# Weight differences, down-scale products and one clearing on VectorE instead of GpSimd, and the second norm and gate tiles scheduled one to two slots sooner

## The chip, the cores and the metric

The kernel runs on one core of a Trainium2 chip. The metric is the device time of one execution in microseconds. TensorE (PE), VectorE (DVE), ScalarE (ACT), GpSimd (Pool) and SyncE (SP, which issues most transfers here) each work through a queue of their own, in order, and wait for each other by semaphores.

## The reference

One transformer layer, pre-norm, on x of 4 x 512 x 256 in bf16, 16 heads of 16, without learned norm weights:

```python
x = x + attention(layernorm(x))          # causal, qkv = x @ W_qkv + b_qkv, softmax, @ W_out + b_out
def _qlinear(x, wq, scale):              # the feed-forward weights are int32, 256 x 704
    W = (wq.astype(jnp.float32) - ZERO_POINT) * scale[:, None]
    return jnp.einsum('bsd,hd->bsh', x, W)
gate = jax.nn.silu(_qlinear(h, wq_gate, s_gate))     # h = layernorm(x), float32 from here on
x = x + _qlinear(gate * _qlinear(h, wq_up, s_up), wq_down, s_down)
```

## The kernel before

**Units and slots.** The work of attention is cut into N = 64 units: a batch (four), four heads, and one tile of 128 queries. A batch has 16 units in two halves of 8. In the first half query tiles 0 and 3 alternate, in the second 1 and 2, so a unit covers 1, 4, 2 or 3 tiles of keys: its scores are 128 x 4 x (128 to 512), and its even units are the shorter ones. Every engine runs a loop `for n in range(LAST)` over slots. In slot n it does its step for unit n minus a lag: TensorE the scores of unit n (`scores`, L706), ScalarE their copy to SBUF (`scores_to_sbuf`, L357), DVE the row maximum and its subtraction for unit n - 2 (`maximum` L513, `subtract_max` L541), ScalarE the exponentials of unit n - 3 (`exponentials` L367), DVE the row sums, their reciprocals and the division for unit n - 5 (`sum_exponentials` L548, `invert_sum`, `divide_by_sum` L562), SP the transposition by DMA of the divided unit n - 5 (`transpose_probs` L244, 4 to 16 blocks of 128 x 128, into a ring of XQ = 4), and TensorE the products with V for unit n - `LAG_PV` (`head_products` L730). There is no other scheduler: the order within a slot is the order of the statements in the loop, and slots of different engines meet only at semaphores.

**Around the units.** The projections of the next batch (`QKV_SLOT`), and for each half c of 8 units a chain with a table of slots (`HALF_SLOT`, counted from 8c): `heads_out` (ScalarE copies the half's outputs), `OT` (TensorE transposes them), `W` (output projection), `res` (two slots of DVE: bias and residual, then the second norm, with a power on Pool, `deviation` L288), `FT` (transposition), `gate` (six slots, one tile of 128 hidden units each), `down` (six slots), `y` (the last addition on DVE and the store). `OT`, `W`, `FT` and the projections share one PSUM bank, each waits for ScalarE's copy of the one before (`x_read`).

**A gate tile** has three steps: `gate_up` on TensorE (L745, 12 matmuls of 256 columns) in slot n, `gate_tanh` on ScalarE (L371) in slot n + 1, and `gate` and `hidden` on DVE (L571, L578) in slot n + `LAG_GATE` = n + 2. `down` (L759) follows three slots behind `gate_up`. Two banks and two buffers serve the tiles. DVE's slot begins

```python
if has_new:
    maximum(new, 1)
...
if gu:
    gate(*gu)
if has_old:
    sum_exponentials(old)
```

where `maximum(new, 1)` issues nothing for units of one or two key tiles.

**The weights.** ScalarE turns the int32 weights to fp32 in slot 0 and casts them to bf16 in three parts in slots 1, 4 and 7 (`whole_weights` L379); between the casts Pool takes the cast part off the fp32 rest (`rests` L293, slots 1 and 4, two instructions of 128 x 1408 each). In slot 8 Pool multiplies the down weights with `s_down` (`scale_down` L298). Ahead of its loop Pool clears both buffers of `k_alone` (L314, L316, 128 x 4096 fp32 each), the second one for batch 1.

Of the kernel before, what the change touches and what calls it, by code (L numbers as in the profile page):

```python
# [5 lines left out]
def preln_attention_ffn(nc, x, w_qkv, b_qk, b_v, w_out, b_out, wq_gate, wq_up, wq_down, s_gate, s_gate_rest,  # L6
# [8 lines left out]
    f32, bf16, i32 = mybir.dt.float32, mybir.dt.bfloat16, mybir.dt.int32  # L15
    ALU, ACT, AX = mybir.AluOpType, mybir.ActivationFunctionType, mybir.AxisListType

    B, S, D = x.shape
# [3 lines left out]
    P = 128  # L22
# [6 lines left out]
    N = B * U  # L29
# [20 lines left out]
    XBLOCKS = 16  # L50


    LAG_MAX, LAG_EXP, LAG_SUM, LAG_PV = 2, 3, 5, 7
    LAST = N + LAG_PV + 17

    def unit(m):

# [8 lines left out]
    for m in range(N):  # L66
# [2 lines left out]

    QK = (("K0", 1, 0, 2, D), ("Q0", 0, 0, 0, 0), ("K1", 1, 1, 3, D + P), ("Q1", 0, 1, 1, P))  # L70
    QKV = ["XT", "K0", "Q0", "K1", "Q1", "V0", "V1"]
    QKV_SLOT = {"XT": 2, "K0": 4, "Q0": 5, "K1": 6, "Q1": 9, "V0": 10, "V1": 12}
    NORM1_SLOT = 0
    HALF_SLOT = {"heads_out": LAG_PV + 7, "OT": LAG_PV + 8, "W": LAG_PV + 9, "res": LAG_PV + 10, "FT": LAG_PV + 12,
                 "gate": LAG_PV + 13, "down": LAG_PV + 16, "y": LAG_PV + 23}
    LAG_GATE = 2
    MIX = [(-1, name, 0) for name in QKV]
    MIX += sorted([(U * b + QKV_SLOT[name], name, b + 1) for b in range(B - 1) for name in QKV] +
                  [(UH * c + HALF_SLOT[name], name, c) for c in range(C) for name in ("OT", "W", "FT")])
    USE = {(name, at): k for k, (_, name, at) in enumerate(MIX)}  # L80

    def mix_at(n):
        return [(name, at) for slot, name, at in MIX if slot == n]

    def half_at(n, name, steps=1):

        for c in range(C):
            k = n - UH * c - HALF_SLOT[name]
            if 0 <= k < steps:
                return c, k  # L90
        return None

    with ExitStack() as ctx:
# [192 lines left out]
        @block.gpsimd  # L286
        def _(pool):
            def deviation(n_sems, k, tiles, t0):  # L288
                pool.wait_ge(n_sems["eps"], k + 1)
                pool.tensor_tensor(dev[:, t0:t0 + tiles], veps[:, t0:t0 + tiles], half[:, 0:tiles],  # L290
                                   ALU.pow).then_inc(n_sems["dev"], 1)

            def rests(part):  # L293
                for j, (rest, w) in enumerate(((wg_f, wg), (wu_f, wu))):
                    pool.wait_ge(w_whole, 2 * (part + 1) + j + 1)
                    pool.tensor_tensor(rest, rest, w[:, part, :, :], ALU.subtract).then_inc(w_rest, 1)

            def scale_down():  # L298
                pool.wait_ge(wd_whole, 2)
                pool.wait_ge(scales, 16 * 5)  # L300
                pool.tensor_tensor(wd[:, 0:HT - 1, :], wd[:, 0:HT - 1, :],
                                   sdown[:, :].unsqueeze(1).to_broadcast([P, HT - 1, D]), ALU.mult).then_inc(wd_ready, 1)
                pool.tensor_tensor(wd[0:HP[-1], HT - 1, :], wd[0:HP[-1], HT - 1, :], sdown[0:HP[-1], :],
                                   ALU.mult).then_inc(wd_ready, 1)

            pool.memset(half[:, :], 0.5).then_inc(blank, 1)
            pool.memset(ident[:, :], 0.0).then_inc(blank, 1)
            pool.memset(mask[:, :, :], 0.0).then_inc(blank, 1)
            pool.wait_ge(blank, 3)
            pool.affine_select(out=ident[:, :], in_=ident[:, :], compare_op=ALU.not_equal, fill=1.0, base=0,  # L310
                               pattern=[[-1, P]], channel_multiplier=1).then_inc(consts, 1)
            pool.affine_select(out=mask[:, :, :], in_=mask[:, :, :], compare_op=ALU.is_ge, fill=MASKED, base=0,
                               pattern=[[0, GH], [-1, P]], channel_multiplier=1).then_inc(consts, 1)
            pool.memset(k_alone[:, 0, :, :].rearrange("p h s -> p (h s)").bitcast(f32), 0.0).then_inc(zeroed, 1)  # L314
            deviation(n1, 0, QT, 0)
            pool.memset(k_alone[:, 1, :, :].rearrange("p h s -> p (h s)").bitcast(f32), 0.0).then_inc(zeroed, 1)  # L316
            for n in range(LAST):
                b, r = divmod(n, U)
                if b < B - 1 and r == NORM1_SLOT + 1:
                    deviation(n1, b + 1, QT, QT * (b + 1))  # L320
                if half_at(n, "res", 2) and half_at(n, "res", 2)[1] == 1:
                    c = half_at(n, "res", 2)[0]
                    deviation(n2, c, HQ, B * QT + HQ * c)
                if n == 1:
                    rests(0)
                if n == 4:
                    rests(1)
                if n == 8:
                    scale_down()

        @block.scalar
        def _(act):
# [74 lines left out]
            for n in range(LAST):  # L407
                if n < N:
                    scores_to_sbuf(n)
                for name, at in mix_at(n):  # L410
                    mix_out(name, at)
                if half_at(n - 1, "gate", HT):
                    gate_tanh(*half_at(n - 1, "gate", HT))
                if 0 <= n - LAG_EXP < N:
                    exponentials(n - LAG_EXP)
                if half_at(n, "heads_out"):
                    heads_out(half_at(n, "heads_out")[0])
                whole_weights(n)

        @block.vector  # L420
        def _(dve):
# [156 lines left out]
            def hidden(c, t):  # L578
# [3 lines left out]
                                               both[0:HP[t], t:t + 1], gate_up_bank(c, t)[0:HP[t], 1, :], ALU.mult,  # L582
                                               ALU.mult).then_inc(hid_ready, 1)

            def finish(c):
                b, i = divmod(c, 2)
                lo, hi = QT * b + TILES[i][0], QT * b + TILES[i][1]
                dve.wait_ge(y_ready, c + 1)
                if c >= 2:
                    dve.wait_ge(stored[c % 2], 16 * (c // 2))  # L590
                nc.vector.tensor_tensor(y_out[:, c % 2, :, :], ps_y[:, :, :], x_sb[:, lo:hi + 1:hi - lo, :],
                                        ALU.add).then_inc(y_done, 1)

            dve.wait_ge(in_x0, 16)
            for phase in range(6):
                first_norm(0, phase)
            dve.wait_ge(in_bias, 16 * 3)
            for name in QKV[1:]:
                bias_projection(name, 0)
# [10 lines left out]
            for n in range(LAST):  # L610
                b, r = divmod(n, U)
                new, old = n - LAG_MAX, n - LAG_SUM
                has_new, has_old = 0 <= new < N, 0 <= old < N
                norm1 = r - NORM1_SLOT if b < B - 1 and NORM1_SLOT <= r < NORM1_SLOT + 2 else None
                res = half_at(n, "res", 2)
                gu = half_at(n - LAG_GATE, "gate", HT)
                if has_new:
                    maximum(new, 1)
                if norm1 is not None:
                    first_norm(b + 1, 3 * norm1)  # L620
                if res:
                    add_bias_out(res[0]) if res[1] == 0 else second_norm(res[0], 2)
# [5 lines that stand above are left out]
                    maximum(new, 2)  # L628
                if norm1 is not None:
                    first_norm(b + 1, 3 * norm1 + 1)  # L630
                if res:
                    add_residual(res[0]) if res[1] == 0 else second_norm(res[0], 3)
                if gu:
                    hidden(*gu)
                if has_old:
                    invert_sum(old)
                if has_new:
                    maximum(new, 3)
                for name, at in mix_at(n - 1):
                    if name in QKV[1:] and n > 0:  # L640
                        bias_projection(name, at)
                if res:
                    second_norm(res[0], 0 if res[1] == 0 else 4)
                if has_old:
                    divide_by_sum(old, (0, 1))
                if has_new:
                    maximum(new, 4)
                if half_at(n, "y"):
                    finish(half_at(n, "y")[0])
                if norm1 is not None:  # L650
                    first_norm(b + 1, 3 * norm1 + 2)
                if res:
                    second_norm(res[0], 1 if res[1] == 0 else 5)
                if has_old:
                    divide_by_sum(old, (2, 3))
                if has_new:
                    subtract_max(new)

        @block.tensor
        def _(pe):  # L660
# [120 lines left out]
            for n in range(LAST):  # L781
                if n < N:
                    scores(n)
                for name, at in mix_at(n):
                    mix_in(name, at)
                if 0 <= n - LAG_PV < N:
                    head_products(n - LAG_PV)
                if half_at(n, "gate", HT):
                    gate_up(*half_at(n, "gate", HT))
                if half_at(n, "down", HT):  # L790
                    down(*half_at(n, "down", HT))
# [45 lines left out]
```

## Time and profile before

| | us |
|---|---|
| median of 3 runs | 380.31 (380.01 to 382.79) |
| profiled execution | 380.05 |
| its span, first to last instruction | 378.2 |
| DVE busy | 347.0 |
| TensorE busy / weight loads | 252.5 / 176.9 |
| ScalarE busy | 225.6 |
| Pool busy | 34.8 |
| mean granted TensorE clock, of full | 0.808 |

The time of the profiled execution is the span and 1.85 us around it. Busy is the time in which an engine has an instruction in progress, also where that instruction is held up inside. An idle time is put down to the instruction or transfer that ended it.

### The profile page before, as it was taken

Reading aid. Unit: us, or ns where it says so; the run is one execution under the profiler, and the core shown is the slowest. Engines: PE = TensorE matmul, PEld = TensorE weight load, DVE = VectorE, ACT = ScalarE, POOL = GpSimd, SP = SyncE. Lnnn points to the kernel's source line nnn. Section 1 sums busy time; section 2 is a strip of 40 time slices with the busy share of each in tenths; the row PEclk is TensorE's granted clock in tenths of the full one; section 3 lists DMA queues with packets and bytes.
Section 4 is the critical chain, followed back from the end, with each engine's and each line's share of the span. In section 5 each row is a group of like instructions: output and inputs, shape, how many; then the busy total and the mean of one; then the engine's idle time right before and its main releaser. Section 6 shows DMA issues by size and latency. Waiting matters only on the chain.

```text
span 378.2 us, 6549 instructions
## 1 busy us (share of the span) xinstructions
PE 252.5 (67%) x2048; PEld 176.9 (47%) x2064; DVE 347.0 (92%) x1620; ACT 225.6 (60%) x359; POOL 34.8 (9%) x29
## 2 busy tenths in 40 slices
PE   0553525746258697587676776897868786677996
PEld 0221213433135565365444664665546554555874
DVE  5489999999999999999999999999999999995642
ACT  1387778766377767654766763858468665621320
POOL 8125630000100000002000000000000000000000
PEclk9986556555558998878998996889669986988999
DMA  7610034543363544442343435451535155526000
GB/s 190 237 25 0 14 71 65 104 85 70 65 76 63 83 79 71 84 100 42 49 93 70 91 57 87 89 109 35 94 69 111 22 91 96 107 43 127 0 29 28
DMA packets 93155, 28.55 MB, mean 75 GB/s; under 512 B 85888, under 2 KB 92608, under 8 KB 93120
## 3 DMA queue, kind: packets, MB, share of 16 engines
q1 hardware_dynamic: 92096, 27.87, 37.8%
q10 hardware_dynamic: 1024, 0.27, 0.3%
q8 instruction: 16, 0.26, 0.3%
q14 instruction: 19, 0.16, 0.2%
HBM read 4.00 MB, written 2.10 MB: 16 GB/s over the span
## 4 chain that ended last, share of the span: by engine, by line
DVE 86%; PE 9%; DMA 2%; ACT 1%; issue 1%; POOL 1%; DVEq 0%
DVE folded_sum L554 16%; DVE probs L545 15%; DVE probs L567 15%; DVE top L539 6%; DVE fold_b L534 5%; DVE fold_c L537 4%; PE ps_f L755 4%; DVE hid L581 4%; DVE gated L575 3%; PE ps_y L768 3%; DVE xn L453 3%; DVE stats L424 3%; DVE fold_a L528 3%; DVE rtotal L560 2%; DVE fold_a L530 1%; DMA probsT<-probs 1%
## 5 line engine op out<-in xcount | busy, mean ns | idle before, releaser
L365 ACT CAST probs<-ps_s 128x512 bf16<-128x512 f32 (+1 forms) x176 | 86.1, 556 | 59.4 <-PE ps_s L726 47.1
L369 ACT ACTIVATE probs<-probs 128x512 bf16<-128x512 bf16 (+1 forms) x64 | 81.9, 1280 | 30.1 <-DVE probs L545 30.1
L723 PE MATMUL ps_s<-k_alone,q_dense 128*128 128x128 bf16 (+3 forms) x250 | 71.7, 368 | 30.4 <-ACT probs L365 29.7
L567 DVE TENSOR_SCALAR probs<-probs,rtotal 128x128 bf16<-128x128 bf16 (+3 forms) x256 | 69.4, 313 | 0.1
L554 DVE SCALAR_TENSOR_TENSOR folded_sum<-probs 128x64 bf16<-128x64 bf16 (+3 forms) x256 | 67.2, 315 | 0.0
L545 DVE TENSOR_SCALAR probs<-probs,top 128x128 bf16<-128x128 bf16 (+3 forms) x256 | 62.8, 306 | 0.1
L755 PE MATMUL ps_f<-x1T,wg 128*128 128x256 bf16 (+1 forms) x288 | 45.4, 301 | 26.1 <-DVE hid L581 25.7
L768 PE MATMUL ps_y<-wd_i,hid 128*128 128x256 f32 (+1 forms) x192 | 57.4, 428 | 0.0
L723 PEld LDWEIGHTS ps_s<-k_alone,q_dense 128*128 128x128 bf16 x256 | 28.0, 115 | 60.4 <-ACT probs L365 42.4
L740 PE MATMUL ps_o<-v_all,probsT 128*128 128x16 bf16 x640 | 26.8, 173 | 36.2 <-DMA probsT<-probs 36.2
L726 PE MATMUL ps_s<-mask,ident 128*128 128x128 bf16 x192 | 48.2, 259 | 1.1 <-issue 1.1
L755 PE MATMUL ps_f<-x1T,wu 128*128 128x256 bf16 (+1 forms) x288 | 47.0, 308 | 0.0
L740 PEld LDWEIGHTS ps_o<-v_all,probsT 128*128 128x128 bf16 x640 | 24.6, 101 | 47.5 <-DMA probsT<-probs 43.0
L755 PEld LDWEIGHTS ps_f<-x1T,wg 128*128 128x128 bf16 (+1 forms) x288 | 27.3, 107 | 33.4 <-DVE hid L581 28.4
L768 PEld LDWEIGHTS ps_y<-wd_i,hid 128*128 128x128 f32 (+1 forms) x192 | 35.9, 207 | 7.9 <-issue 4.2
L290 POOL TENSOR_TENSOR dev<-veps,half 128x2 bf16<-128x2 bf16 (+1 forms) x12 | 10.7, 889 | 308.1 <-DVE veps L438 308.1
L376 ACT ACTIVATE tanh_g<-ps_f,half_gate 128x256 f32<-128x256 f32 (+1 forms) x48 | 23.6, 492 | 25.1 <-PE ps_f L755 25.1
L755 PEld LDWEIGHTS ps_f<-x1T,wu 128*128 128x128 bf16 (+1 forms) x288 | 32.3, 112 | 6.0
L575 DVE SCALAR_TENSOR_TENSOR gated<-tanh_g,ps_f 128x256 f32<-128x256 f32 (+1 forms) x48 | 19.7, 411 | 12.7 <-ACT tanh_g L376 12.7
L539 DVE TENSOR_REDUCE top<-fold_c 128x4 bf16<-128x256 bf16 x64 | 26.2, 409 | 0.1
L726 PEld LDWEIGHTS ps_s<-mask,ident 128*128 128x128 bf16 x192 | 22.5, 117 | 3.6 <-issue 1.3
L581 DVE SCALAR_TENSOR_TENSOR hid<-gated,both,ps_f 128x256 f32<-128x256 f32 (+1 forms) x48 | 22.6, 472 | 0.4
(84 smaller groups left out, 290.7 us busy)
## 6 DMA issues: line engine op xcount, KB each, us to landing
out<-y_out SPq DMA_DIRECT2D x8, 256.0 KB, 2.8
k_alone<-k_dense SPq DMA_DIRECT2D x64, 16.0 KB, 1.8
probsT<-probs SPq DMA_TRANSPOSE x64, 3.7
x_sb<-in_x SPq DMA_DIRECT2D x1, 768.0 KB, 8.3
wg_i<-in_wq_gate SPq DMA_DIRECT2D x1, 704.0 KB, 8.4
wu_i<-in_wq_up SPq DMA_DIRECT2D x1, 704.0 KB, 8.3
wd_i<-in_wq_down SPq DMA_DIRECT2D x1, 640.0 KB, 9.1
wqkv<-in_w_qkv SPq DMA_DIRECT2D x1, 384.0 KB, 5.7
```

Source lines behind the costliest of these rows:

```text
L365: nc.scalar.copy(unit_cols(m)[:, w * i:w * (i + 1)], ps_s[:, k % RING, 0:w]).then_inc(scores_out, 1)
L369: nc.scalar.activation(unit_cols(m), unit_cols(m), ACT.Exp, scale=SCALE).then_inc(exp_done, 1)
L539: nc.vector.tensor_reduce(top[:, m % U, :], E, AX.X, ALU.max).then_inc(top_done, 1)
L545: done = nc.vector.tensor_scalar(v, v, top[:, m % U, h:h + 1], None, ALU.subtract)
L554: done = nc.vector.scalar_tensor_tensor(folded_sum[:, h, 0:w], v[:, 0:w], 1.0, v[:, w:2 * w], ALU.mult, ALU.add, accum_out=total[:, m % U, ...
L567: done = nc.vector.tensor_scalar(v, v, rtotal[:, m % U, h:h + 1], None, ALU.mult)
L581: nc.vector.scalar_tensor_tensor(hid[0:HP[t], c % 2, t, :], gated[0:HP[t], k % 2, :], both[0:HP[t], t:t + 1], gate_up_bank(c, t)[0:HP[t], ...
L723: done = nc.tensor.matmul(bank[:, w * j:w * (j + 1)], q_dense[:, b % 2, h // 8, P * qt:P * qt + P], k_alone[:, b % 2, h, 0:w], start=(qt > ...
L726: done = nc.tensor.matmul(bank[:, w * (j + 1) - P:w * (j + 1)], ident[:, :], mask[:, 0, :], start=False, stop=True)
L740: done = nc.tensor.matmul(ps_o[:, TILES[i].index(qt), f:f + HD], probsT[:, m % XQ, (qt + 1) * h + kb, :], v_all[:, QT * b + kb, f:f + HD], ...
L755: done = nc.tensor.matmul(gate_up_bank(c, t)[0:h, j, :], w[:, p // KT, p % KT, P * t:P * t + h], x1T[:, c % 2, p % KT, :], start=(p == 0), ...
L768: done = nc.tensor.matmul(ps_y[:, q, :], hid[0:h, c % 2, t, P * q:P * q + P], wd[0:h, t, :], start=(t == 0 and q == 0), stop=(t == HT - 1) ...
```

## The change

Four things change.

- Pool's `rests` and `scale_down` become DVE's. DVE issues `rests(0)` in slot 3, `rests(1)` in slot 6 and `scale_down` in slot 9, behind `hidden` and ahead of `invert_sum`. Their tiles and types stay.
- The clearing of `k_alone[:, 1]` moves from Pool to DVE, behind the first norm of batch 0.
- `LAG_PV` is 6 instead of 7, `LAG_GATE` 1 instead of 2. `gate_tanh` is in the slot of its `gate_up`, behind the exponentials. Counted from 8c + `LAG_PV`: `W` 8 (was 9), `res` 9 (10), `FT` 11 (12), `gate` 11 (13), `down` 14 (16), `y` 20 (23). `LAST` is 84 instead of 88.
- `W` is in the slot of `OT`, late: behind `head_products` on TensorE and behind the exponentials on ScalarE. The first norm of the next batch and some projections move by a slot.

```diff
-    LAG_MAX, LAG_EXP, LAG_SUM, LAG_PV = 2, 3, 5, 7
-    LAST = N + LAG_PV + 17
+    LAG_MAX, LAG_EXP, LAG_SUM, LAG_PV = 2, 3, 5, 6
+    LAST = N + LAG_PV + 14
@@
-    QKV_SLOT = {"XT": 2, "K0": 4, "Q0": 5, "K1": 6, "Q1": 9, "V0": 10, "V1": 12}
-    NORM1_SLOT = 0
-    HALF_SLOT = {"heads_out": LAG_PV + 7, "OT": LAG_PV + 8, "W": LAG_PV + 9, "res": LAG_PV + 10, "FT": LAG_PV + 12,
-                 "gate": LAG_PV + 13, "down": LAG_PV + 16, "y": LAG_PV + 23}
-    LAG_GATE = 2
+    QKV_SLOT = {"XT": 3, "K0": 4, "Q0": 5, "K1": 7, "Q1": 8, "V0": 10, "V1": 11}
+    NORM1_SLOT = 1
+    HALF_SLOT = {"heads_out": LAG_PV + 7, "OT": LAG_PV + 8, "W": LAG_PV + 8, "res": LAG_PV + 9, "FT": LAG_PV + 11,
+                 "gate": LAG_PV + 11, "down": LAG_PV + 14, "y": LAG_PV + 20}
+    LAG_GATE = 1
@@
-    def mix_at(n):
-        return [(name, at) for slot, name, at in MIX if slot == n]
+    def mix_at(n, late=False):
+
+        return [(name, at) for slot, name, at in MIX if slot == n and (name == "W") == late]
@@ Pool
-            def rests(part):
...
-            pool.memset(k_alone[:, 1, :, :].rearrange("p h s -> p (h s)").bitcast(f32), 0.0).then_inc(zeroed, 1)
...
-                if n == 1:
-                    rests(0)
-                if n == 4:
-                    rests(1)
-                if n == 8:
-                    scale_down()
@@ ScalarE's slot
-                if half_at(n - 1, "gate", HT):
-                    gate_tanh(*half_at(n - 1, "gate", HT))
                 if 0 <= n - LAG_EXP < N:
                     exponentials(n - LAG_EXP)
+                for name, at in mix_at(n, True):
+                    mix_out(name, at)
+                if half_at(n, "gate", HT):
+                    gate_tanh(*half_at(n, "gate", HT))
@@ DVE
+            def rests(part):
+
+                for j, (rest, w) in enumerate(((wg_f, wg), (wu_f, wu))):
+                    dve.wait_ge(w_whole, 2 * (part + 1) + j + 1)
+                    nc.vector.tensor_tensor(rest, rest, w[:, part, :, :], ALU.subtract).then_inc(w_rest, 1)
+
+            def scale_down():
+                dve.wait_ge(wd_whole, 2)
+                nc.vector.tensor_tensor(wd[:, 0:HT - 1, :], wd[:, 0:HT - 1, :],
+                                        sdown[:, :].unsqueeze(1).to_broadcast([P, HT - 1, D]), ALU.mult).then_inc(wd_ready, 1)
+                nc.vector.tensor_tensor(wd[0:HP[-1], HT - 1, :], wd[0:HP[-1], HT - 1, :], sdown[0:HP[-1], :],
+                                        ALU.mult).then_inc(wd_ready, 1)
@@ DVE, ahead of the loop
                 first_norm(0, phase)
+            nc.vector.memset(k_alone[:, 1, :, :].rearrange("p h s -> p (h s)").bitcast(f32), 0.0).then_inc(zeroed, 1)
@@ DVE's slot, behind hidden
+                if n in (3, 6):
+                    rests((n - 3) // 3)
+                if n == 9:
+                    scale_down()
@@ TensorE's slot
                 if 0 <= n - LAG_PV < N:
                     head_products(n - LAG_PV)
+                for name, at in mix_at(n, True):
+                    mix_in(name, at)
                 if half_at(n, "gate", HT):
```

## Rows read from the trace of the kernel before

**Rows 1.** The page, busy line and slices (40 equal ones, tenths; PEclk: granted clock).

```profile
PE 252.5 (67%) x2048; PEld 176.9 (47%) x2064; DVE 347.0 (92%) x1620; ACT 225.6 (60%) x359; POOL 34.8 (9%) x29
...
DVE  5489999999999999999999999999999999995642
...
PEclk9986556555558998878998996889669986988999
```

**Rows 2.** The timeline of Pool: start us, us, engine, line, operation, names, shapes, count.

```profile
27.38 3.14 POOL L296 TENSOR_TENSOR wg_i<-wg_i,wg 128x1408 f32<-128x1408 f32 x1 [3.44 <-ACT wg L391]
```

**Rows 3.** The timeline of DVE, 0 to 62 us; in brackets the idle time before.

```profile
7.69 4.35 DVE L453 TENSOR_SCALAR xn<-centred,rdev 128x256 bf16<-128x256 bf16 x4
...
16.07 0.35 DVE L511 TENSOR_SCALAR k_dense<-k_dense,bias_qk 128x512 bf16<-128x512 bf16 x1 [4.03 <-ACT k_dense L350]
...
24.25 1.52 DVE L453 TENSOR_SCALAR xn<-centred,rdev 128x256 bf16<-128x256 bf16 x4
...
27.84 2.96 DVE L534 TENSOR_TENSOR fold_b<-fold_a 128x512 bf16<-128x512 bf16 x1
30.83 2.83 DVE L537 TENSOR_TENSOR fold_c<-fold_b 128x256 bf16<-128x256 bf16 x1
...
37.81 0.42 DVE L534 TENSOR_TENSOR fold_b<-fold_a 128x512 bf16<-128x512 bf16 x1
...
38.27 0.29 DVE L537 TENSOR_TENSOR fold_c<-fold_b 128x256 bf16<-128x256 bf16 x1
...
38.74 5.65 DVE L567 TENSOR_SCALAR probs<-probs,rtotal 128x128 bf16<-128x128 bf16 x2
...
44.64 0.40 DVE L567 TENSOR_SCALAR probs<-probs,rtotal 128x128 bf16<-128x128 bf16 x2
...
49.42 3.94 DVE L545 TENSOR_SCALAR probs<-probs,top 128x128 bf16<-128x128 bf16 x4
...
60.56 0.73 DVE L545 TENSOR_SCALAR probs<-probs,top 128x128 bf16<-128x128 bf16 x4
```

**Rows 4.** Groups by form, DVE: count, busy us, mean ns of one, idle before.

```profile
L575 DVE SCALAR_TENSOR_TENSOR gated<-tanh_g,ps_f 128x256 f32<-128x256 f32 x40 | 16.5, 412 | 11.3 <-ACT tanh_g L376 11.3
...
L591 DVE TENSOR_TENSOR y_out<-ps_y,x_sb 128x512 f32<-128x512 f32 x8 | 5.4, 681 | 2.4 <-PE ps_y L768 2.4
```

**Rows 5.** The timeline of DVE, 230 to 250 us: two divisions, two slot starts.

```profile
233.46 0.61 DVE L567 TENSOR_SCALAR probs<-probs,rtotal 128x512 bf16<-128x512 bf16 x2
...
238.97 0.41 DVE L575 SCALAR_TENSOR_TENSOR gated<-tanh_g,ps_f 128x256 f32<-128x256 f32 x1
...
242.79 0.54 DVE L567 TENSOR_SCALAR probs<-probs,rtotal 128x384 bf16<-128x384 bf16 x2
...
248.57 0.41 DVE L575 SCALAR_TENSOR_TENSOR gated<-tanh_g,ps_f 128x256 f32<-128x256 f32 x1
```

**Rows 6.** Line 248, transpositions issued at 234.1 and 243.4: from issue to landing.

```profile
DMA to landing us min/median/max: 4.3/4.3/4.3
...
DMA to landing us min/median/max: 4.0/4.0/4.0
```

**Rows 7.** The timelines of DVE, TensorE and ScalarE, 340 to 362 us.

```profile
342.34 1.01 DVE L567 TENSOR_SCALAR probs<-probs,rtotal 128x384 bf16<-128x384 bf16 x4
...
342.95 1.44 PE L755 MATMUL ps_f<-x1T,wg 128*128 128x256 bf16 x6
...
345.71 0.47 ACT L376 ACTIVATE tanh_g<-ps_f,half_gate 128x256 f32<-128x256 f32 x1 [6.60 <-PE ps_f L755]
...
359.57 0.82 PE L755 MATMUL ps_f<-x1T,wg 128*128 128x256 bf16 x6
...
361.08 0.47 ACT L376 ACTIVATE tanh_g<-ps_f,half_gate 128x256 f32<-128x256 f32 x1 [1.64 <-PE ps_f L755]
```

**Rows 8.** TensorE's timeline at 230 us, and a window (length, busy times, PEclk, DMA).

```profile
230.55 0.59 PE L740 MATMUL ps_o<-v_all,probsT 128*128 128x16 bf16 x16 [3.01 <-DMA probsT<-probs]
...
231.00:240.00 9.00, 9.00 (x47) 5.62 (x43) 9.00 (x46) 4.18 (x7) 0.00 (x0) 0.50 0.46 86
```

More of the change, by code:

```diff
@@ L291, in deviation @@
                                    ALU.pow).then_inc(n_sems["dev"], 1)
-            def rests(part):
[L294 to L304, printed above, removed]
             pool.memset(half[:, :], 0.5).then_inc(blank, 1)
```

## The prediction

> **What bounds the kernel now.** I read the busy line and the slices of the page first [rows 1]. VectorE (DVE) is busy for 347.0 of 378.2 us, and from the fourth slice to the thirty-fifth, some 30 to 340 us, nine tenths or more. No other engine comes near that. So between 30 and 340 us an instruction added to DVE costs its length, a wait of DVE costs its length too, and what TensorE or ScalarE do costs nothing as long as DVE never waits for them. Ahead of that stretch lies a start of some 20 us, behind it a tail of 35 us (DVE's last division ends at 342.34 + 1.01 = 343.35 [rows 7]).
>
> Then I asked whether DVE's busy time is work. In the timeline it isn't all [rows 2, 3]. Pool's 3.14 us subtraction begins at 27.38, and DVE's `fold_b`, elsewhere 0.42, takes 2.96 us at 27.84. The next Pool instruction meets `fold_c`: 2.83 instead of 0.29. At 38.74 two divisions take 5.65 instead of 0.40, at 49.42 four subtractions 3.94 instead of 0.73. The four `xn` of the first norm, 1.52 at 24.25, take 4.35 at 7.69 beside Pool's memset. DVE stands still, counted as busy, while Pool works on SBUF.
>
> **Pool's work to DVE.** Removed: 2.54 + 2.54 + 5.25 + 3.21 = 13.5 us of such standing. Added: four fp32 subtractions of 1,408 columns, one product of 1,280 and one of 256. No DVE instruction with two fp32 inputs in SBUF is in the trace. The nearest with fp32 tensors take 412 ns for 256 columns and 681 for 512 [rows 4], so 1.05 ns a column: 1.62 us, 1.49 and 0.41. Sum 4 x 1.62 + 1.49 + 0.41 = 8.4, less some 0.1 where instructions overlap: 8.3. Bounds: twice the rate (4.5 us), and Pool's own 3.1 us for each large one (16 us). I take 8.3, the nearest rows. All of it lies in DVE's full stretch. Net -5.2 us (-9 to +3). ScalarE's casts that feed it are two slots earlier, and I see no wait there.
>
> **The clearing.** `xn` then ends 2.8 us sooner, at 9.2. The memset of 4,096 fp32 columns comes behind it; at 1.05 ns a column that is 4.4 us, to 13.6 (at twice the rate to 11.4; nothing is the floor). DVE stood idle for 4.03 us ahead of its bias at 16.07 [rows 3], which could now come at 13.2. So the memset is all but hidden, and the start is 2.4 us shorter (bounds 0 and 2.8). Without the idle stretch it would cost its 4.4.
>
> **The sooner slots.** This decides. `LAG_PV` falls from 7 to 6, `LAG_GATE` from 2 to 1, and "gate" follows `LAG_PV` by 11 instead of 13 slots. A gate tile is `gate_up` on TensorE in slot n, `gate_tanh` on ScalarE now in the same slot, `gate` on DVE in slot n + 1. TensorE's queue in slot n is, in order: `scores`, `head_products(n-6)`, `gate_up`. And `head_products(n-6)` needs the transposed probabilities of a unit that DVE divides only in slot n-1. So a ring closes: division in slot n-1, transposition, products, tile, tanh, DVE in slot n+1, with one DVE slot and the subtraction ahead of it to cover them. Before, the same things had three slots.
>
> I worked out two places with today's times [rows 5 to 7]. A tile takes 359.57 to 361.08 = 1.5 us from its first matmul to its tanh at the higher clock, and the tanh 0.5.
> Unit 41 (twelve blocks): divided at 242.79 + 0.54 = 243.33; issued 243.4, landed 4.0 later at 247.4; products, an estimate from their 12 matmuls, 0.4; tile 1.5; tanh 0.5: 249.8. DVE's slot n + 1 begins at 248.57 with just such a `gate`. Wait 1.2 us.
> Unit 39 (sixteen blocks): divided at 233.46 + 0.61 = 234.07; issued 234.1, landed 4.3 later at 238.4; products 0.55; tile and tanh 2.0: 240.95. DVE's slot begins at 238.97. Wait 2.0 us.
> Units of four and eight blocks move less and so should land sooner, and their slot is stretched by the wait before, so I price them at nothing.
>
> Units alternate short and long, so tiles 0, 2 and 4 of each half meet a long one. Even halves meet twelve blocks, odd ones sixteen. A slot without an earlier `gate` and `hid` is 0.7 shorter (two instructions like the 412 ns one of [rows 4], which overlap a little), which tile 0 pays. Halves 0 and 2: tile 0's 1.9 are hidden by the next batch's first norm in the same slots (its four `xn` alone take 1.52 [rows 3], its statistics come on top), 1.2 + 0.9 (a projection's bias, 0.35, covers some) = 2.1 each. Half 4: 1.9 + 1.2 + 1.2 = 4.3. Half 6, in DVE's loop for three tiles: 1.9 + 1.2 = 3.1. Odd halves: 1 and 3, 2.7 + 2.0 + 2.0 less 0.6 of biases = 6.1 each; 5, 6.7. Sum 11.6 + 18.9 = 30.5 us.
>
> Two additions. At the lower clock a tile takes 342.95 to 345.71 = 2.76, 1.25 more. The granted clock's digits between 140 and 340 us average 8.0; taken in the middle of their tenths, 0.85 of full [rows 1], that is 30% of the time at 1.2 GHz: 18 waits x 0.30 x 1.25 = 6.8 us. And "res" follows "W" by one slot, while "W" waits for `oT`, and that for `heads_out`, which ScalarE now does behind the late tanh; the last tile comes behind "W" on TensorE. For six halves I take 0.5 us each, 3 us (bounds 0 and 9). Behind a waiting `gate` stand DVE's sums, divisions and maxima of two units, and behind these the next transposition, so no wait is given back. Sum of the waits: 40.3 us. Lower bound nothing, if the ring fits; upper 62, with every tile at 1.2 GHz (30.5 + 22.5) and the residual chain at its bound.
>
> **The tail.** Three tiles of half 6 move ahead of the last division: 3 x 0.7 = 2.1 us more DVE work there. From the last division to half 7's first tile it is 343.35 to 359.57 = 16.2 us, with all of half 6's tiles between the links of half 7's chain. I estimate 3 us less there, since the projection follows the transposition within one slot and fewer tiles stand between. Net -1 (bounds: -5, three tiles of 1.5 us gone from the tail; +2.1, nothing gained).
>
> **Sum.** The profiled execution took 380.05 us (span 378.2 and 1.85 around it), 0.26 under the median shown. 380.05 - 5.2 - 2.4 - 1.0 + 40.3 = 411.8, so 412.
>
> **Rivals.** A, the ring fits and DVE never waits: 380.05 - 8.6 = 371.5, faster. It decides from the point at which the chain from the division's end (4.0 + 0.4 + 2.0, or 4.3 + 0.55 + 2.0, 6.4 to 6.9 us) is shorter than what DVE does in between (243.33 to 248.57 is 5.2, 234.07 to 238.97 is 4.9). For it speaks that DVE's slices stand at nine today [rows 1], tanhs and all; against it, that today's tanh has a slot more. I give it 0.11.
> B, only part of the waits: the odd halves' alone, 380.05 - 8.6 + 18.9 = 390.4, fewer still if slots come out longer than I read them. For it: a wait lengthens its slot and so covers the next. From 376 to 396, 0.13.
> C, TensorE falls to the lower clock at each wait. TensorE waited 3.01 us for `probsT` at 230.55, and from 231 to 240 the granted clock is 0.50, all of it at the lower level [rows 8]. All 18 waits 1.25 longer is 22.5 instead of 6.8: 427.5. 0.14.
> The Trainium skill (TensorE: Matmul & The Clock Gate, "HAM oscillation") describes C's mechanism: a transfer wait before each burst of matmuls brings the clock down each time. By it the sum would be 427, by the trace's average 412; the trace shows both, falls after some waits and none after others.
>
> **Numbers.** The forecast itself, waits of 25 to 50 us, has 0.62: 396 to 421. Range for eight in ten: 384 to 430, which leaves out A, the lower end of B and a fall beyond C. A measurement of this kernel tells about 1% from no change. Faster by over 1% (A): 0.11. Within 1%, 376.5 to 384 (part of B): 0.05. Slower: 0.84.
>
> **What would show it.** Right: idle time of DVE ahead of `gated`, released by `tanh_g`, in the middle of the span, twice to three times in each half, 1 to 3 us, longer where four key tiles are transposed; DVE's share well below 92%; TensorE waiting for `probsT` ahead of nearly every long unit; `fold_b` and its like all at their short times; `xn` at 1.5 us; DVE's subtractions at 1.6. Wrong: those waits absent, with PE's tiles done before DVE's slot begins, for which transpositions landing in under 3 us would be the likeliest cause; or DVE's fp32 instructions at twice their price, which moves the time by 8.

## The result, and the profile after

The changed kernel takes 425.55 us (422.12 to 429.68, 4 runs) against 380.41 before: a ratio of 1.114, 95% interval 1.106 to 1.123. Ratios and intervals, here and below, leave out the few executions that fell into a slower state of the chip (429.68 is one), while the medians are of all, so that the medians don't divide to the ratio. The profiled execution took 425.88, its span is 424.1 us.

The page of the changed kernel, busy line, slices and the chain that ended last:

```profile
PE 268.2 (63%) x2049; PEld 182.0 (43%) x2064; DVE 343.7 (81%) x1627; ACT 227.7 (54%) x359; POOL 16.2 (4%) x22
...
DVE  4799999899889697999997886989996879753432
...
PEclk9956656658888696958998987888995969558969
...
DVE 42%; PE 20%; DMA 19%; issue 11%; ACT 5%; POOL 2%; POOLq 0%; SPq 0%; ACTq 0%; DVEq 0%
```

The last line is the chain that ended last, by engine; before the change it was

```profile
DVE 86%; PE 9%; DMA 2%; ACT 1%; issue 1%; POOL 1%; DVEq 0%
```

DVE is busy for about as long as before, 343.7 against 347.0 us [rows 1], but in 46 us more of span. Its slices stand at 9 from the third on, with one 8, and break from the eleventh on. The transposition by DMA had 2% of the chain and now has 19%.

The waits of the changed kernel, over all and then DVE's alone from 60 to 385 us (engine, line, released by: us in total, times, longest). `probsT` are the transposed probabilities, `ps_f` a tile's products in PSUM, `p_sb` the output projection that `res` takes up, `rdev` the reciprocal in a norm whose power Pool computes:

```profile
PE ps_o L741 <- DMA probsT<-probs: 108.5, 41, 5.7
ACT tanh_g L357 <- PE ps_f L756: 108.0, 39, 8.6
DVE gated L558 <- ACT tanh_g L357: 59.8, 35, 7.2
```

```profile
DVE gated L558 <- ACT tanh_g L357: 41.4, 27, 3.9
DVE p_sb L475 <- ACT p_sb L326: 1.8, 2, 1.6
DVE rdev L429 <- POOL dev L291: 1.5, 5, 0.3
```

Transposition, products and tile, tanh, `gate` on DVE: the ring is there by its three waits. One turn of it in the timelines of DVE, TensorE and ScalarE, with line 249's transposition issued at 339.2:

```profile
338.50 0.60 DVE L550 TENSOR_SCALAR probs<-probs,rtotal 128x512 bf16<-128x512 bf16 x2
...
343.43 0.99 DVE L528 TENSOR_SCALAR probs<-probs,top 128x384 bf16<-128x384 bf16 x4
347.30 0.42 DVE L558 SCALAR_TENSOR_TENSOR gated<-tanh_g,ps_f 128x256 f32<-128x256 f32 x1 [2.88 <-ACT tanh_g L357]
```

```profile
DMA to landing us min/median/max: 4.4/4.4/4.4
```

```profile
343.58 0.60 PE L741 MATMUL ps_o<-v_all,probsT 128*128 128x16 bf16 x16 [5.02 <-DMA probsT<-probs]
344.03 1.44 PE L756 MATMUL ps_f<-x1T,wg 128*128 128x256 bf16 x6
```

```profile
346.79 0.47 ACT L357 ACTIVATE tanh_g<-ps_f,half_gate 128x256 f32<-128x256 f32 x1 [5.81 <-PE ps_f L756]
```

The unit is divided at 339.10, landed at 343.6, multiplied by 344.0; the tile takes 2.76 us at the lower clock, to 346.79; DVE, done with its slot at 344.42, takes the tile at 347.30. The chain is 8.2 us long, DVE's own work beside it 5.3. At the higher clock, with the 1.25 us that a tile then takes less, it would be some 6.9 (an estimate).

The start, in DVE's timeline (to be read beside [rows 3]):

```profile
7.71 1.52 DVE L436 TENSOR_SCALAR xn<-centred,rdev 128x256 bf16<-128x256 bf16 x4
10.03 3.47 DVE L593 MEMSET k_alone<- 128x4096 f32 x1 [0.80 <-issue]
13.41 0.23 DVE L494 TENSOR_SCALAR k_dense<-k_dense,bias_qk 128x512 bf16<-128x512 bf16 x1
...
25.25 0.42 DVE L517 TENSOR_TENSOR fold_b<-fold_a 128x512 bf16<-128x512 bf16 x1
25.59 1.62 DVE L572 TENSOR_TENSOR wg_i<-wg_i,wg 128x1408 f32<-128x1408 f32 x1
...
51.01 0.69 DVE L511 TENSOR_TENSOR fold_a<-probs 128x1024 bf16<-128x1024 bf16 x1
...
52.53 1.49 DVE L576 TENSOR_TENSOR wd_i<-wd_i,sdown 128x1280 f32<-128x1280 f32 x1
```

`xn` and `fold_b` have their short times, the fp32 instructions 1.62 and 1.49 us. The `fold_a` that begins at 61.21 in the kernel before begins at 51.01 here; and the kernel before has the product of the down weights already behind it, which here still costs 1.8 us. So 8.4 us are won. The swap did what it should.

### The profile page after: what moved, and what is told of

It reads as the page before. It is cut to its first block, busy times and chain, and to the rows that moved or that the text cites. A ratio compares the mean times of both kernels' runs of the same rounds, so it can differ in the third digit from the quotient of the medians.

```text
span 424.1 us, 6549 instructions
## 1 busy us (share of the span) xinstructions
PE 268.2 (63%) x2049; PEld 182.0 (43%) x2064; DVE 343.7 (81%) x1627; ACT 227.7 (54%) x359; POOL 16.2 (4%) x22
## 4 chain that ended last, share of the span: by engine, by line
DVE 42%; PE 20%; DMA 19%; issue 11%; ACT 5%; POOL 2%; POOLq 0%; SPq 0%; ACTq 0%; DVEq 0%
DMA probsT<-probs 19%; PE ps_f L756 12%; DVE folded_sum L537 9%; DVE probs L550 7%; DVE probs L528 4%; PE ps_y L769 3%; DVE top L522 3%; PE ps_o L741 2%; DVE xn L436 2%; ACT tanh_g L357 2%; DVE gated L558 2%; DVE fold_b L517 2%; DVE hid L564 2%; POOL dev L291 2%; DVE stats L407 2%
## 5 line engine op out<-in xcount | busy, mean ns | idle before, releaser
L724 PE MATMUL ps_s<-k_alone,q_dense 128*128 128x128 bf16 (+3 forms) x253 | 70.4, 360 | 21.2 <-ACT probs L346 19.9
L741 PEld LDWEIGHTS ps_o<-v_all,probsT 128*128 128x128 bf16 x640 | 22.5, 101 | 125.4 <-DMA probsT<-probs 122.4
L550 DVE TENSOR_SCALAR probs<-probs,rtotal 128x128 bf16<-128x128 bf16 (+3 forms) x256 | 64.4, 294 | 0.1
L769 PE MATMUL ps_y<-wd_i,hid 128*128 128x256 f32 (+1 forms) x192 | 62.3, 458 | 0.0
L528 DVE TENSOR_SCALAR probs<-probs,top 128x128 bf16<-128x128 bf16 (+3 forms) x256 | 59.7, 295 | 0.1
L756 PE MATMUL ps_f<-x1T,wu 128*128 128x256 bf16 (+1 forms) x288 | 51.9, 331 | 0.0
L756 PE MATMUL ps_f<-x1T,wg 128*128 128x256 bf16 (+1 forms) x288 | 51.2, 328 | 0.7 <-ACT x1T L328 0.7
L769 PEld LDWEIGHTS ps_y<-wd_i,hid 128*128 128x128 f32 (+1 forms) x192 | 39.6, 227 | 9.3 <-issue 4.4
L756 PEld LDWEIGHTS ps_f<-x1T,wu 128*128 128x128 bf16 (+1 forms) x288 | 34.8, 121 | 8.5
L756 PEld LDWEIGHTS ps_f<-x1T,wg 128*128 128x128 bf16 (+1 forms) x288 | 29.4, 114 | 9.5 <-issue 1.8
```

The lines of the kernel that those rows point to most:

```text
L528: done = nc.vector.tensor_scalar(v, v, top[:, m % U, h:h + 1], None, ALU.subtract)
L550: done = nc.vector.tensor_scalar(v, v, rtotal[:, m % U, h:h + 1], None, ALU.mult)
L724: done = nc.tensor.matmul(bank[:, w * j:w * (j + 1)], q_dense[:, b % 2, h // 8, P * qt:P * qt + P], k_alone[:, b % 2, h, 0:w], start=(qt > ...
L741: done = nc.tensor.matmul(ps_o[:, TILES[i].index(qt), f:f + HD], probsT[:, m % XQ, (qt + 1) * h + kb, :], v_all[:, QT * b + kb, f:f + HD], ...
L756: done = nc.tensor.matmul(gate_up_bank(c, t)[0:h, j, :], w[:, p // KT, p % KT, P * t:P * t + h], x1T[:, c % 2, p % KT, :], start=(p == 0), ...
L769: done = nc.tensor.matmul(ps_y[:, q, :], hid[0:h, c % 2, t, P * q:P * q + P], wd[0:h, t, :], start=(t == 0 and q == 0), stop=(t == HT - 1) ...
```

## The experiments

A measured time stands beside the time of the kernel before on the same chip. What is given as a wait is from the list of waits or the timeline of that kernel.

**1. The moves alone.** The kernel before with the work moved to DVE; all slots as before. Against the changed kernel (`...`: the slot tables, `LAST` and the place of `gate_tanh` and `W`, put back in the same way):

```diff
-    LAG_MAX, LAG_EXP, LAG_SUM, LAG_PV = 2, 3, 5, 6
+    LAG_MAX, LAG_EXP, LAG_SUM, LAG_PV = 2, 3, 5, 7
...
-    LAG_GATE = 1
+    LAG_GATE = 2
```

> The work moved from Pool to DVE, on the slots of the kernel before. Theory (the swap gains, the slots lose): the swap is worth what the changed kernel shows at its start, 57.41 minus 46.94 us at the end of DVE's slot 7, less the 1.8 us of the down weights' product: 8.6 us, so about 371.7. Rival (the swap loads DVE, the bound engine, and is part of the loss): above 380, up to 389.

372.61 us against 380.94, ratio 0.978 (0.973 to 0.983). DVE has no wait but one of 0.2 us from 60 to 335 us, and its last division ends at 334.77 instead of 343.35. The rival falls: the move gains 8.3 us and is no part of the loss.

**2. The clearing back on Pool**, otherwise as 1.

> The work moved to DVE on the slots of the kernel before, but for the clearing, which stays with Pool. Theory (the swap of the weight work 5.9 us, the clearing 2.7 us of the 8.6 seen at the start of the changed kernel's trace): 2 to 3 us slower than the 372.6 with all moves, 374.5 to 376. Rival (the first norm's end does not set the start): within 0.7 us of 372.6.

375.55 against 380.77, ratio 0.985 (0.980 to 0.990), where the moves with the clearing had 0.978. The medians lie 2.9 us apart, as expected, though the intervals overlap a little. The trace has the place: a `fold_a` of DVE's loop begins at 31.88 with the clearing on DVE, at 35.12 with it on Pool. And `xn` has its long time back, as in [rows 3], where with the clearing on DVE it takes 1.52:

```profile
7.73 4.35 DVE L437 TENSOR_SCALAR xn<-centred,rdev 128x256 bf16<-128x256 bf16 x4
```

So it is Pool's memset that lengthens it.

**3. The sooner slots alone.** The kernel before with the change's slots; subtractions, product and clearing on Pool.

> The sooner slots alone, on the kernel before: the subtractions, the product and the clearing stay with Pool. Theory (two parts that add): moving the work alone took 380.9 to 372.6, 8.3 us; so the changed kernel's 425.6 plus 8.3, 434, range 429 to 439. Rival (Pool's standing time is partly hidden once DVE waits anyway): 425 to 429.

440.49 against 382.51, ratio 1.152 (1.145 to 1.159): 58 us lost where the sum of parts had 53.6, and 1.5 us outside the range. Only the place of a wait is read from its trace, in the timelines of Pool and DVE:

```profile
30.21 2.85 POOL L296 TENSOR_TENSOR wu_i<-wu_i,wu 128x1408 f32<-128x1408 f32 x1
33.01 1.02 POOL L290 TENSOR_TENSOR dev<-veps,half 128x4 bf16<-128x4 bf16 x1
```

```profile
34.06 0.18 DVE L448 RECIPROCAL rdev<-dev 128x4 f32<-128x4 bf16 x1 [9.86 <-POOL dev L290]
```

With the first norm one slot later, its power stands behind the subtractions in Pool's queue, and DVE waits 9.86 us for it. So the two parts of the change don't add: the move also clears Pool's queue for the later norm.

**4. LAG_GATE alone put back.** The changed kernel with

```diff
-    LAG_GATE = 1
+    LAG_GATE = 2
```

> The changed kernel with LAG_GATE 2, so that DVE takes each tile one slot later. Theory (a ring with one slot of cover too few, longest wait in the middle 3.9 us, slots of 4.5 us and more): the waits for tanh_g in the middle vanish, those for TensorE's late slots stay without price, 372 to 382. Rival (TensorE at its lower clock, whatever the lag, sets the pace): above 400.

391.08 against 380.94, ratio 1.026 (1.021 to 1.030). TensorE still waits 81.8 us for `probsT`, ScalarE 78.2 us for tiles, and from 60 to 335 us DVE has no wait on `tanh_g` left: 34.5 us come back, at a mean granted clock of 0.807, hardly above the 0.794 of the changed kernel. The rival falls, but the time is 9 us above the range. In DVE's waits from 60 to 335 us stands what the tiles' waits had covered:

```profile
DVE p_sb L475 <- ACT p_sb L326: 8.9, 5, 2.6
DVE y_out L587 <- PE ps_y L769: 3.4, 2, 2.0
DVE rdev L429 <- POOL dev L291: 1.1, 2, 0.9
```

The output projection and the last addition come too soon as well: `res` follows `W` by one slot, and `W` stands behind the products that wait for `probsT`; `y` follows the last `down` by one.

**5. LAG_PV alone put back**, everything that counts from it one slot later, LAG_GATE 1.

```diff
-    LAG_MAX, LAG_EXP, LAG_SUM, LAG_PV = 2, 3, 5, 6
+    LAG_MAX, LAG_EXP, LAG_SUM, LAG_PV = 2, 3, 5, 7
```

> The changed kernel with LAG_PV 7, all half slots one later with it, LAG_GATE 1 as in the change. Theory: the transposition has a slot more, so TensorE's slot no longer waits for it much; a tile then ends where TensorE's own work lets it, 3 to 5.5 us into DVE's slot as before the change, with 0.5 for the tanh, against slots of 4.5: waits of 0 to 1 us remain for some tiles, 375 to 390. Rival (LAG_GATE is the whole loss): above 405.

380.68 against 380.94, ratio 0.998 (0.994 to 1.002). From 60 to 335 us the waits for `tanh_g` are 2.5 us in all. One slot between DVE and the tile is enough if the transposition isn't in it.

**6. Both lags put back**; `W` with `OT`, and `res`, `FT` and the tiles still one to two slots sooner after it than before.

> The changed kernel with both lags put back, LAG_PV 7 and LAG_GATE 2; W with OT, res, FT and the tiles stay a slot sooner after LAG_PV than they were. Theory (the cover of two slots is all that the loss hangs on): no waits for tanh_g in the middle, the residual's chain one slot sooner costs 0 to 3 us, the tail is no shorter than with the moves alone: 372 to 377. Rival (the sooner residual chain, not the tile, is a cost of its own): 380 or more, with waits for p_sb in the middle.

376.55 against 380.77, ratio 0.987 (0.983 to 0.991). The four corners, as medians: LAG_PV and LAG_GATE 6 and 1, 425.6; 6 and 2, 391.1; 7 and 1, 380.7; 7 and 2, 376.6. Taking `LAG_GATE` from 2 to 1 costs 34.5 us with the early products and 4.1 with the late ones. The loss is in the two together. `res` is one slot behind `W` here as in experiment 4, yet DVE waits only 1.2 us for `p_sb` from 60 to 335 us, not 8.9: those waits, too, hang on the early products.

**7. The tile ahead of the products.** The changed kernel; nothing is later, only TensorE's order differs:

```diff
+                if half_at(n, "gate", HT):
+                    gate_up(*half_at(n, "gate", HT))
                 if 0 <= n - LAG_PV < N:
                     head_products(n - LAG_PV)
                 for name, at in mix_at(n, True):
                     mix_in(name, at)
-                if half_at(n, "gate", HT):
-                    gate_up(*half_at(n, "gate", HT))
```

> The changed kernel with gate_up ahead of head_products in TensorE's slot, nothing else. Theory (the tile waits for the transposition that stands ahead of it in TensorE's queue): DVE's waits for tanh_g in the middle, 41 us, all but vanish, apart from the last tile of a half, whose tanh is behind W; 375 to 388. Rival (the tile is late because one slot is too short for TensorE and ScalarE, whatever the order): waits stay at 30 us or more, above 410.

386.60 against 380.94, ratio 1.014 (1.009 to 1.018): 39 us come back by an order alone, with both short lags in place. The waits for `tanh_g` from 60 to 335 us fall from 41 to 4.1 us; TensorE still waits 81.3 us for `probsT`, now behind the tile. What stood in DVE's way is the transposition ahead of the tile in TensorE's queue.

**8. W ahead of the products too**, as 7, with `W` behind `OT` on both engines.

> The changed kernel with gate_up ahead of head_products, and W too, directly behind OT, on both engines. Theory (the 8.8 us that DVE waits for p_sb with gate_up first come from W standing behind the transposition): these waits fall to about 1 us, 377 to 382. Rival (the chain OT, copy, W, copy is itself too long for one slot): 384 or more.

389.35 against 382.51, ratio 1.020 (1.015 to 1.025), not faster than 7. The theory falls, and the time lies in the rival's range: over the whole span the waits for `p_sb` go from 8.8 to 5.2 us, those for `tanh_g` rise from 18.6 to 23.1. ScalarE now waits for `W` ahead of its exponentials. Whether that is the whole exchange stays open.

**9. heads_out ahead of the tanh** on ScalarE, in the changed kernel.

> The changed kernel with heads_out ahead of gate_tanh in ScalarE's slot. In the changed kernel's tail the half's last products end at 389.7 and their copy starts at 392.64, behind the tanh of a tile at the lower clock. Theory (the copy behind the tile lengthens the chain to the second norm, in the tail and in the middle): tail shorter by 2 to 3 us, the small waits for p_sb and for the last tile of the halves gone, 2 to 5 us: 418 to 423. Rival (only the ring of the tiles counts): 424 to 427.

429.35 against 382.51, ratio 1.122 (1.116 to 1.129), no gain; the median is above both ranges. In the tail the copy moves up to 394.20, half a microsecond behind the products of 393.69, and nothing follows it, as TensorE's own queue has the tile and a `down` ahead of the transposition `OT`:

```profile
394.02 1.44 PE L756 MATMUL ps_f<-x1T,wg 128*128 128x256 bf16 x6
395.25 1.49 PE L756 MATMUL ps_f<-x1T,wu 128*128 128x256 bf16 x6
396.53 1.38 PE L769 MATMUL ps_y<-wd_i,hid 128*128 128x256 f32 x4
397.75 0.39 PE L698 MATMUL ps_x<-ident,o_all 128*128 128x128 bf16 x4
```

**10. The clock.** The changed kernel with 8 (and with 4) extra matmuls ahead of `head_products` in the slots of tiles 0, 2 and 4 of every half, the last one included, into the bank that the tile then overwrites:

```diff
+                tile = half_at(n, "gate", HT)
+                if tile and tile[1] % 2 == 0:
+                    if HT * tile[0] + tile[1] >= 2:
+                        pe.wait_ge(hid_ready, HT * tile[0] + tile[1] - 1)
+                    for _ in range(8):
+                        nc.tensor.matmul(gate_up_bank(*tile).rearrange("p j s -> p (j s)"), ident[:, :],
+                                         mask[:, :, :].rearrange("p h k -> p (h k)"), start=True, stop=True)
                 if 0 <= n - LAG_PV < N:
                     head_products(n - LAG_PV)
```

> The changed kernel with 8 extra matmuls of 512 columns on TensorE in the slots of tiles 0, 2 and 4 of each half, ahead of head_products, into the bank that the tile overwrites afterwards. They fill the wait for the transposition (2 to 5 us) and cost 1.7 us at the higher clock, 3.4 at the lower. In the changed kernel 11 of the 20 tiles that stand in DVE's way ran at the lower clock, 1.25 us longer each. Theory (the clock adds some 14 us to the waits): long tiles run at the higher level, DVE's waits in the middle fall from 41 to some 30 us, 410 to 418. Rival (the ring alone, and TensorE has no time to spare in these slots): 425 or more.

> The same with 4 extra matmuls, 0.9 to 1.7 us. Theory: fewer tiles are kept at the higher clock, between the time with none and the time with eight, 412 to 424. Rival: 425 or more.

423.52 and 422.30 against 380.61, ratios 1.110 (1.103 to 1.116) and 1.109 (1.103 to 1.115), where the changed kernel has 1.114 (1.106 to 1.123): the intervals overlap, and a gain is not clear of the noise. With 8, the tiles that start at the lower level (six matmuls in 1.36 to 1.44 us, not 0.82) fall from 11 of the 20 that count (tiles 0, 2 and 4, as far as DVE takes them ahead of its last division) to 2, and the mean granted clock of the execution rises from 0.79 to 0.86. DVE's waits for `tanh_g` in the middle fall only from 41.4 to 37.2 us. With 8 the time lies between the two ranges. With 4 it is within the theory's 412 to 424, but not above the time with 8, as the theory wanted.

Part of what the clock may give is paid back by the extra work. A short unit's tile becomes late: DVE waits 1.83 us for tile 1 of half 1. And the last half's tiles lie in the tail, where TensorE's matmuls are on the chain that ends last:

```profile
397.93 2.61 PE L792 MATMUL ps_f<-mask,ident 128*128 128x512 bf16 x8
400.32 1.49 PE L756 MATMUL ps_f<-x1T,wg 128*128 128x256 bf16 x6
```

Three such groups put off the tile behind them by 2.39, 1.73 and 1.73 us. DVE's last division ends at 381.31 us instead of 384.77, but the tail behind it takes 41.7 us instead of 39.3. So the times don't bound what the clock is worth. The 3.5 us at the last division are no more than the spread of the changed kernel's own times (422.1, 425.2 and 425.9 us), and what the clock is worth without the extra work stays open.

**11. The best of both.** As 1, with `W` in the slot of `OT`, late in it.

> The work on DVE, the slots of the kernel before, and only W taken into OT's slot, late in it. Theory: nothing in the middle changes, as res stays two slots behind; in the tail W no longer stands behind a tile, and the 1.3 us for which DVE waited for p_sb fall away: 0 to 1.5 us under the 372.6 of the moves alone, 371 to 373. Rival (W late delays OT's successors and the tiles of the same slot): 374 or more.

373.71 against 382.51, ratio 0.980 (0.976 to 0.984), as 1 with its 0.978; the median lies between the two ranges. The wait for `p_sb` is gone from DVE's list, that for `tanh_g` up from 12.7 to 16.3 us, all in the tail. By the medians the fastest kernel of the study is 1, with nothing but the moves; between it and this one the intervals don't decide.

## Why the prediction was right

The forecast was 412 in a range of 384 to 430, for 425.6, by the mechanism it named. The profiled 425.88 is 14 us above the sum of 411.8, near the upper end of the range. The ring was sized 6.8 us too small and the tail 8.2 (with the 2.7 us of DVE's work that moved ahead of the last division it is 7.2 us dearer, not 1 cheaper). The moves gave 0.8 us more than priced. By its steps:

- **Pool's work to DVE.** 13.5 us of standing gone, 8.3 added: the swap without the clearing gained 5.2 us in experiment 2, as forecast. 1.62, 1.49 and 0.41 us were the lengths to the hundredth. The fp32 rate of instructions with one input in PSUM held for two in SBUF.
- **The clearing.** Sized at 4.4 us by that same rate, it took 3.47. A write alone is faster than that slope, 0.85 ns a column. But it began at 10.03, 0.8 us behind `xn`, so that the bias came at 13.41, close to the 13.6 of the forecast: two errors that nearly cancel. Both steps together were priced at 7.6 us and gave 8.3 to 8.4, by experiment 1 and by the trace.
- **The ring.** The sum of the waits was 40.3 us, 30.5 for long units, 6.8 for the clock and 3 for the residual's chain. DVE's waits before its last division, read from the timeline half by half, against the 30.5 of the first term. The third row counts the tiles 0, 2 and 4 that ran at the lower clock. The fourth, an estimate made afterwards, adds 1.25 us for each of them to the forecast, but for tile 0 of halves 0 and 2, which the norm covers:

| half | 0 | 1 | 2 | 3 | 4 | 5 | 6 |
|---|---|---|---|---|---|---|---|
| forecast, higher clock | 2.1 | 6.1 | 2.1 | 6.1 | 4.3 | 6.7 | 3.1 |
| measured, `tanh_g` | 4.2 | 7.3 | 1.5 | 8.8 | 2.9 | 8.7 | 7.9 |
| tiles at the lower clock | 3 | 1 | 1 | 2 | 0 | 2 | 2 |
| forecast with these | 4.6 | 7.4 | 2.1 | 8.6 | 4.3 | 9.2 | 5.6 |

  41.4 us in all, and 3.3 for `p_sb` and `rdev`. Of the halves before the last units, the odd ones with sixteen blocks are the dear ones, as said. Some single waits agree (2.07 at 232.56 us, 1.92 at 334.93, for a forecast of 2.7 and 2.0), but the nine tiles at the higher clock waited from 0.2 to 2.7 us, 1.3 on average, which is less than forecast. One reason is that most transpositions of twelve blocks landed in 3.7 us, not 4.0. Short units, priced at nothing, took 3.2 of the 41.4 us.

  Half 6 is a step that failed: 3.1 forecast, 7.9 measured. It was priced as if DVE's slots were as full as before. But the last subtraction ends at 367.48, and half 6's first `gate` is at 370.27: DVE has no new unit left, and without its maximum and subtraction less work covers the ring. The clock explains 2.5 of the 4.8 us at most, as in experiment 10 half 6 waited 5.8 us with its tiles at the higher clock.

  Behind each wait DVE also loses the overlap with the instruction before: its last division ends at 384.77. From 343.35, less the 8.4 won, plus 2.1 for half 6's tiles and 0.6 for a `y` that is now ahead of it, that leaves 47.1 us for the ring, not 40.3.
- **The clock.** Of the 20 tiles that count, 11 ran at the lower level (two of them for a moment less than wholly), where the average of the trace before had 30%: the mean of an execution says little about the moment after a wait. Nine of them are uncovered, which at 1.25 us each makes 11.3 us, not 6.8. The fourth row then sums to 41.8 for the 41.4 measured. That is a match and no proof, since a long wait of TensorE and a slow tile come together; in experiment 10, which held the clock up, the waits fell by 4.2 us only.
- **The residual's chain, 3 us.** In the changed kernel it shows 1.8 us of waits for `p_sb`, since the tiles' waits cover it. Uncovered, in experiment 4, it is 8.9 us, with 3.4 more for `y`. It was sized for its cover, and the expectation of experiment 4 took it at nothing: that is the miss there. Experiment 6 shows that it is dear only behind the early products.
- **The tail: the step that failed most.** Net 1 us less was forecast, with "3 us less there, since the projection follows the transposition within one slot and fewer tiles stand between". From last division to end it took 39.3 us, where it had taken 34.85. The timeline of TensorE:

```profile
389.17 0.49 PE L741 MATMUL ps_o<-v_all,probsT 128*128 128x16 bf16 x12 [5.10 <-DMA probsT<-probs]
389.51 1.44 PE L756 MATMUL ps_f<-x1T,wg 128*128 128x256 bf16 x6
390.74 1.49 PE L756 MATMUL ps_f<-x1T,wu 128*128 128x256 bf16 x6
392.02 1.28 PE L769 MATMUL ps_y<-wd_i,hid 128*128 128x256 f32 x4
393.36 0.38 PE L698 MATMUL ps_x<-ident,o_all 128*128 128x128 bf16 x4
```

  With half 6's tiles gone from it, TensorE stands for 5.10 us ahead of the last products. Its granted clock is 1.00 up to 389.1 and 0.60 from there to 393.4, where it has a tile and a `down` ahead of `OT`: 4.2 us from products to `OT`, where the kernel before needed 1.6. Half 7's first tile starts 17.6 us behind the last division, not 13.2 as forecast or 16.2 as before. The larger part of the loss comes behind that: from this tile to the end it takes 21.8 us, before 18.6. TensorE had waited again, for `xn` and `x1T`, and its granted clock is 0.53 from 402.3 to 409.4. From last division to end it is 0.86 on average, against 0.94 before. The clock isn't all of it: in experiment 6, with three tiles fewer in a tail at 0.95, the tail took 35.9 us. So the work taken out of the tail was worth nothing at either clock.
- **Rival A** (the ring fits) is refuted by experiments 4, 5 and 7, each of which takes one link out of DVE's one slot and gets 34 to 45 us back. **Rival B** (the odd halves alone) by half 0 and half 6. **Rival C** (the clock each time, 427) came nearest in time, and for part of its reason: the clock did fall, though at 11 of the 20 tiles and not at every one. Experiment 10 held it up at most of them and won 2 to 3 us in the medians, but with work of its own in the tail, so that it doesn't settle C's share. That the loss needs both short lags, and that an order alone gives 39 us back, holds whatever that share is. The Trainium skill (TensorE: Matmul & The Clock Gate, "HAM oscillation") describes those falls after transfer waits, and the trace agrees, with tiles of 2.76 us at 344.03 and 389.51, both behind waits of 5 us, but not each time: behind the waits of 2.64 and 2.72 us at 230.13 and 332.50 the tile ran at the higher level. How far the falls set the pace here, no run shows.

## What to carry to other kernels

Before a consumer is moved a slot nearer, write down the whole ring from the engine that is full back to itself, with every transfer in it and everything that stands ahead of each link in its engine's queue. If it is longer than one slot, the difference is lost each time: here 7 us against 5 us of work. An order within a slot can be worth as much as a slot: a tile put ahead of the matmuls that wait for a transfer gave 39 us back with every lag as short as before. And an engine that is busy may be standing: compare the same instruction beside and away from the work of Pool.

## What the runs showed that I had not expected

- A memset of 4,096 fp32 columns takes 3.47 us on DVE, 1.18 columns per nanosecond, and 3.51 on Pool; fp32 subtractions of two SBUF inputs take 1.62 us on DVE for what took Pool 3.14.
- A DVE instruction beside one of Pool's can take many times its length, up to 5.65 instead of 0.40 us for two divisions. The long ones of [rows 3] are gone where Pool's work is.
- Extra matmuls in TensorE's waits raise the mean granted clock from 0.79 to 0.86 and change the ratio by 0.005, within the noise; in the tail, where nothing waits for a transfer, they only cost.
- In experiment 6, with both lags put back, DVE's last division ends at 337.81, 3.0 us later than with the moves alone, while TensorE's tail, with three tiles fewer, is no shorter: the span is 373.7 against 369.6. No sooner slot of this study won time.
